# One stretch of 128 sorted edges for two neighbouring nodes in place of one of 64 for each node

**Profiler page.** How to read it: one execution, slowest core, us unless ns; L and a number is a source line. 1 busy time by engine, 2 the same in 40 slices (tenths; PEclk the granted TensorE clock), 3 DMA queues, 4 the chain that set the end, 5 groups by cost and what they waited for, 6 DMA issues and landing times.

```text
span 1820.1 us, 36476 instructions
## 1 busy us (share of the span) xinstructions
PE 1647.2 (91%) x13554; PEld 1452.7 (80%) x13554; DVE 1308.1 (72%) x2669; ACT 1131.6 (62%) x2030; POOL 132.0 (7%) x127
## 2 busy tenths in 40 slices
PE   0555699999999999999979999999999999999998
PEld 0343488888888888888869999888888888888887
DVE  4966978888988889888587777855555555555554
ACT  5744755566656665565357776766666666666664
POOL 5574200000000000000110000000000000000000
PEclk9876599999999999999999999999999999999999
DMA  7554466656756566665730111000000000000000
GB/s 209 173 155 133 100 118 117 132 110 121 138 111 128 112 124 132 116 123 116 153 104 13 45 33 33 30 13 13 1 13 13 1 13 12 1 13 12 1 13 12
DMA packets 365118, 136.89 MB, mean 75 GB/s; under 512 B 322903, under 2 KB 360847, under 8 KB 364972
## 3 DMA queue, kind: packets, MB, share of 16 engines
q1 hardware_dynamic: 359372, 118.31, 30.3%
q0 software_dynamic: 5600, 16.44, 3.1%
HBM read 43.10 MB, written 12.92 MB: 31 GB/s over the span
## 4 chain that ended last, share of the span: by engine, by line
PE 78%; DVE 7%; DMA 4%; POOL 3%; ACT 3%; issue 3%; SPq 1%; ACTq 0%; DVEq 0%
PE psum L1077 27%; PE psum L995 26%; PE psum L1091 15%; PE psum L978 7%; DMA turned<-counts 2%; POOL win L612 2%; DMA x_sb<-in_x_dram 2%; POOL blk_i L604 1%; DVE hot_lo L1421 1%; DVE hot_hi L1421 1%; ACT vring L787 1%; DVE h_lo L1573 1%; SPq L508 1%; ACT counts L772 1%; PE psum L1017 1%
## 5 line engine op out<-in xcount | busy, mean ns | idle before, releaser
L995 PE MATMUL psum<-vring,turned 128*128 128x258 f16 x4452 | 594.6, 274 | 12.6 <-DVE acc L1433 6.1
L772 ACT ACTIVATE counts<-psum 128x392 bf16<-128x392 f32 x800 | 375.3, 496 | 278.7 <-PE psum L978 271.4
L1573 DVE TENSOR_TENSOR h_lo<-relu_out,h_hi 128x512 fp32r<-128x512 f32 (+1 forms) x416 | 272.5, 660 | 322.4 <-ACT h_hi L855 320.3
L853 ACT ACTIVATE relu_out<-psum,bn_cols 128x512 f32<-128x512 f32 (+1 forms) x416 | 314.9, 757 | 283.2 <-PE psum L1077 282.8
L995 PEld LDWEIGHTS psum<-vring,turned 128*128 128x128 bf16 x4452 | 409.5, 98 | 67.4 <-issue 10.8
L855 ACT ACTIVATE h_hi<-psum,bn_cols 128x512 fp32r<-128x512 f32 (+1 forms) x416 | 312.5, 751 | 0.0
L1433 DVE TENSOR_TENSOR acc<-acc,psum 128x774 f32<-128x774 f32 (+1 forms) x221 | 204.6, 929 | 110.5 <-PE psum L995 108.4
L978 PE MATMUL psum<-hot_hi,hot_lo 128*128 128x98 bf16 x3200 | 248.6, 212 | 36.3 <-ACT counts L772 27.5
L1421 DVE TENSOR_TENSOR hot_lo<-wide_lo,iota_lo 128x1024 bf16<-128x1024 bf16 x400 | 273.9, 685 | 1.5 <-ACT wide_hi L779 1.5
L978 PEld LDWEIGHTS psum<-hot_hi,hot_lo 128*128 128x128 bf16 x3200 | 208.3, 100 | 64.0 <-DVE hot_hi L1421 22.6
L1421 DVE TENSOR_TENSOR hot_hi<-wide_hi,iota_hi 128x800 bf16<-128x800 bf16 x400 | 227.5, 569 | 0.0
(11 more groups left out here) (172 smaller groups left out, 1654.0 us busy)
## 6 DMA issues: line engine op xcount, KB each, us to landing
values_scratch<-vs SPq DMA_DIRECT2D x7, 906.5 KB, 5.9
x_sb<-in_x_dram SPq DMA_DIRECT2D x7, 896.0 KB, 9.5
vring<-values_scratch SPq DMA_DIRECT2D x24, 258.0 KB, 2.9
xn<-in_x_dram SPq DMA_DIRECT2D x10, 512.0 KB, 3.8
out_dram<-acc SPq DMA_DIRECT2D x10, 512.0 KB, 3.4
turned<-counts SPq DMA_TRANSPOSE x318, 2.7
w_raw<-in_L_ffn_W_dram SPq DMA_DIRECT2D x16, 256.0 KB, 5.0
w_raw<-in_L_ffn_Wo_dram SPq DMA_DIRECT2D x8, 256.0 KB, 5.8
```

Source lines behind the costliest of these rows:

```text
L772: act.activation(counts[par][:, :, u * UC:(u + 1) * UC], src, ACT.Copy).then_inc(cnt_ps_free, 1)
L853: act.activation(relu_out[layer][m][:, 0:n * P], psum[:, 2 * layer + m, 0:n * P], ACT.Relu, bias=shift, scale=scale)
L995: last = pe.matmul(psum[:, 2 + SUM_N * ((slot + par) % 2) + r, 0:VW], turned_of(tile, par, first + r), vring[par][tile // 2][:, tile % 2, ...
L1573: dve.tensor_tensor(h[1][:, m, 0:n * P], relu_out[l][m][:, 0:n * P], h[0][:, m, 0:n * P].bitcast(f32), ALU.subtract).then_inc(h_ready[l], 1)
```

**Old kernel.**

| | before |
|---|---|
| median of 3 runs | 1820.73 us (1819.59 to 1822.02) |
| profiled execution | 1821.73 us, span 1820.1 us |
| PE / DVE / ACT / POOL busy | 91% / 72% / 62% / 7% |
| granted TensorE clock, mean | 0.963 |
| first one-hot operations of the second stage | about 182 us |
| last sums of the second stage | about 936 us |

**Reference program.**

```python
x = x + gnn(layernorm(x), [src, dst])
x = x + ffn(layernorm(x))

# gnn: row, col = src, dst
neigh = x[col]
w = sigmoid(relu(neigh @ W1 + b1) @ W2 + b2)
num = segment_sum(neigh * w, row, num_segments=6250)
den = segment_sum(w, row, num_segments=6250)
out = where(den > 0, num / maximum(den, 1e-12), 0)

# ffn: batch norm and relu behind the first two layers
w = softmax(mean(x, 0) @ Wr + br)          # x is [1, 6250, 256] here
h = relu(bn1(einsum('bfd,edh->bfeh', x, W1) + b1))
h = relu(bn2(einsum('bfeh,ehk->bfek', h, W2) + b2))
y = einsum('bfed,fe->bfd', einsum('bfeh,ehd->bfed', h, Wo) + bo, w)
```

**Change tried.** A partition now stands for two neighbouring nodes (2p and 2p+1 of a block of 256), so there are 25 columns of searches and not 50, and each window has 128 edges and one more. The relative node (0, 1, or 2 for edges beyond) times 49 is added to the high part of `src`. The blocks of all columns have buffers of their own and are gathered at once. The check of the order stands behind all coarse counts. The loads of `dst` for that check and of the first two groups of `x` are issued ahead of the small weights. The lists are turned inside the loop over the seven groups, and not behind it; a factor `keep` for the fallback is put on the counts, and the values' own power of two comes with the row. The last group of counts has 64 columns, not 128: it holds 64 pairs of nodes.

```diff
-NT2 = 2 * NPAIR
-SLOT = 64
-WIN = SLOT + 1
+SLOTS = P
+WIN = SLOTS + 1
-NSG = NT2 // SG
+NSG = NPAIR // SG
-BLK_BUFS = 4
+BLK_BUFS = NSG
+TAIL_C = (NT * P - (NPAIR - 1) * 2 * P) // 2
+TAIL_B = NPAIR - 1
+TAIL_NU = TAIL_C // UC
+TOTAL_NU = TAIL_B * NU + TAIL_NU
+TOTAL_NCG = TAIL_B * NCG + TAIL_C // CG
...
-        def stream(at, steps, per_pair, ahead):
+        def stream(q, at, steps, per_pair, ahead):
             for i in range(2 * per_pair * at // steps, 2 * per_pair * (at + 1) // steps):
-                yield divmod(i + ahead, per_pair)
+                later, step = divmod(i + ahead, per_pair)
+                b = 2 * known(q) + 2 + later
+                if b < TAIL_B or b == TAIL_B and step < per_pair * TAIL_C // P:
+                    yield 2 * q + 2 + later, later % 2, step
...
+            sp.dma_start(order_i[:, 0:SORT_N], ...
+            load_x(0)
             sp.dma_start(w1_sb[:, :, :], ...
...
+            for lot in range(1, len(STAT_LOTS)):
+                early = (1, 3)[lot - 1]
+                sp.wait_ge(blk_in[early], 16 * SG)
+                load_x(lot)
...
-            pool.iota(node_i[:, :], pattern=[[P, NT2]], base=0, channel_multiplier=1)
+            pool.iota(node_i[:, :], pattern=[[2 * P, NPAIR]], base=0, channel_multiplier=2)
...
-                for g in range(g0, min(g1, BLK_BUFS)):
+                for g in range(g0, g1):
                     fetch_blocks(g)
...
             for g in range(NSG):
                 fetch_windows(g)
-
-                while ahead < NSG and (ahead - BLK_BUFS if ahead < BLK_BUFS + 2 else ahead - 2) <= g:
-                    fetch_blocks(ahead)
-                    ahead += 1
...
 (ScalarE)
+            def take_list(g, k, list_):
+                act.wait_ge(lists_tp, 2 * g + k + 1)
+                act.activation(list_[:, g * SG:(g + 1) * SG, :].rearrange("p t c -> p (t c)"),
+                               psum[:, 6, :].bitcast(bf16)[:, 0:SG * P], ACT.Copy).then_inc(lists_ready, 1)
             for b in range(NG):
                 gate_layer(b)
                 if b + 1 < NG:
                     take_rows(b + 1)
+                if 2 <= b < NSG + 2:
+                    take_list(b - 2, 0, hi_list)
                 gate_exp(b)
+                if 2 <= b < NSG + 2:
+                    take_list(b - 2, 1, lo_list)
...
-            for g in range(NLG):
-                (both lists turned and taken here, behind the loop)
...
-                act.activation(counts[par][:, :, u * UC:(u + 1) * UC], src, ACT.Copy).then_inc(cnt_ps_free, 1)
+                act.activation(counts[par][:, :, u * UC:(u + 1) * UC], src, ACT.Copy, scale=keep[:, :]).then_inc(cnt_ps_free, 1)
...
 (TensorE)
+            for b in range(NG):
+                gate_layer1(b)
+                if b + 1 < NG:
+                    gate_rows(b + 1)
+                if 2 <= b < NSG + 2:
+                    turn_list(b - 2, 0, hi16)
+                gate_layer2(b)
+                if 2 <= b < NSG + 2:
+                    turn_list(b - 2, 1, lo16)
...
 (VectorE)
-                after(dve.tensor_tensor(slot_ok[:, t0:t1, :], dest, node_cmp[:, t0:t1].unsqueeze(2).broadcast_to([P, LG, WIN]), ALU.is_equal))
+                for t in range(t0, t1):
+                    after(dve.tensor_scalar(slot_rel[:, t, :], dest[:, t, :], node_cmp[:, t:t + 1], 2.0, ALU.subtract, ALU.min))
...
-                if b in (1, 3, 5):
-                    fill_slots(b // 2)
+                if 1 <= b < NSG + 1:
+                    fill_slots(b - 1)
...
-            fill_slots(3)
-            fill_slots(4)
```

More of the change, by code:

```diff
@@ L19 @@
 E_PAD = (NBLK + 1) * BLK
-FRONT = SLOT
+FRONT = SLOTS
 SORT_P = 125
@@ L126, in program @@
         general_i = sb(stack, "general_i", [P, 1], i32)
-        gate_p2 = sb(stack, "gate_p2", [P, NT2], f32)
-        p2_fold = sb(stack, "p2_fold", [P, NT2], f32)
+        gate_p2 = sb(stack, "gate_p2", [P, NT], f32)
+        keep = sb(stack, "keep", [P, 1], f32)
         lists = ExitStack()
@@ L160, in program @@
         b2_sb = sb(ph1, "b2_sb", [P, 1], f32)
[L161 to L164, removed]
+        node_i = sb(ph1, "node_i", [P, NPAIR], i32)
+        node_id = sb(ph1, "node_id", [P, NPAIR], f32)
+        node_cmp = sb(ph1, "node_cmp", [P, NPAIR], f32)
         less = sb(ph1, "less", [P, 2, BLK], bf16)
-        node_half = sb(ph1, "node_half", [P, NT2], f32)
+        node_half = sb(ph1, "node_half", [P, NPAIR], f32)
         signs = sb(ph1, "signs", [P, 2, BLK], bf16)
[L168 to L174, removed]
+        n_blocks = sb(ph1, "n_blocks", [P, NPAIR], f32)
+        block_f = sb(ph1, "block_f", [P, NPAIR], f32)
+        block_i = sb(ph1, "block_i", [P, NPAIR], i32)
+        n_less = sb(ph1, "n_less", [P, NPAIR], f32)
+        sign_sum = sb(ph1, "sign_sum", [P, NPAIR], f32)
+        row_f = sb(ph1, "row_f", [P, NPAIR], f32)
+        row_i = sb(ph1, "row_i", [P, NPAIR], i32)
         blk_i = [sb(ph1, f"blk_i{i}", [P, SG, BLK], i32) for i in range(2)]
@@ L178, in program @@
         more_blk.close()
[L179 to L183, removed]
+        slot_rel = sb(ph1, "slot_rel", [P, NPAIR, WIN], bf16)
+        slot_hi = sb(ph1, "slot_hi", [P, SG, SLOTS], i32)
+        slot_lo = sb(ph1, "slot_lo", [P, SG, SLOTS], i32)
+        hi16 = sb(ph1, "hi16", [P, NPAIR, SLOTS], bf16)
+        lo16 = sb(ph1, "lo16", [P, NPAIR, SLOTS], bf16)
+        sb(ph1, "blocks_rest", [P, 3200], bf16)
         early = ExitStack()
@@ L192, in program @@
         early.close()
-        win = sb(ph1, "win", [P, NT2, 2 * WIN], i32)
+        win = sb(ph1, "win", [P, NPAIR, 2 * WIN], i32)
         ph1.close()
@@ L293, in program @@
         row_ready = sem("row_ready")
-        win_in = [sem(f"win_in{g}") for g in range(NLG)]
+        win_in = [sem(f"win_in{g}") for g in range(NSG)]
         slots_ready = sem("slots_ready")
@@ L366, in program @@
         v_rows = values.rearrange("(t p) w -> p t w", p=P)
+        v_pairs = values[0:TAIL_B * 2 * P, :].rearrange("(b p two) w -> p b (two w)", p=P, two=2)
+        v_tail = values[TAIL_B * 2 * P:NT * P, :].rearrange("(p two) w -> two p w", two=2)
         def sum_rows(slot):
@@ L410, in chunks @@
                 one(c, c % 2, False, c == N_CHUNK - 1)
[L413 to L417, removed]
         def block_edges(g, j):
-            return blk_i[blk_buf(g)][:, j, :].bitcast(u16).rearrange("p (k two) -> p k two", two=2)[:, :, 0]
+            return blk_i[g][:, j, :].bitcast(u16).rearrange("p (k two) -> p k two", two=2)[:, :, 0]
         def act_counts(g):
@@ L451, in _, with load_x @@
                          allow_slow_non_contiguous=True).then_inc(samp_in, 16)
+            sp.dma_start(order_i[:, 0:SORT_N], dst[FRONT:FRONT + N_EDGES, 0:1].rearrange("(p k) o -> p (k o)", k=SORT_N)).then_inc(order_in, 16)
+            sp.dma_start(order_i[:, SORT_N:SORT_N + 1],
+                         dst[FRONT + SORT_N:FRONT + SORT_N + N_EDGES, 0:1].rearrange("(p k) o -> p (k o)", k=SORT_N)[:, 0:1],
+                         allow_slow_non_contiguous=True).then_inc(order_in, 16)
+            def load_x(lot):
+                for b in range(*STAT_LOTS[lot]):
+                    sp.dma_start(x_sb[:, b * GT:(b + 1) * GT, :], x_tiles[:, b * GT:(b + 1) * GT, :]).then_inc(x_in[lot], 16)
+            load_x(0)
             sp.dma_start(w1_sb[:, :, :], g_w1.rearrange("(k p) h -> p k h", p=P)).then_inc(gate_w_in, 16)
@@ L495, in load_values @@
             def load_values(q, par, tiles):
-                for k in range(-(-tiles // 2)):
-                    n = min(2, tiles - 2 * k)
-                    sp.dma_start(vring[par][k][:, 0:n, :], v_rows[:, bass.ds(QT * q + 2 * k, n), 0:2 * VW]).then_inc(v_in[par], 16)
+                if tiles < QT:
+                    for half in range(2):
+                        sp.dma_start(vring[par][0][half * TAIL_C:(half + 1) * TAIL_C, 0, :], v_tail[half]).then_inc(v_in[par], 16)
+                    return
+                for k in range(2):
+                    sp.dma_start(vring[par][k][:, :, :].rearrange("p two w -> p (two w)").unsqueeze(1),
+                                 v_pairs[:, bass.ds(2 * q + k, 1), :]).then_inc(v_in[par], 16)
             load_values(0, 0, QT)
@@ L519, in body @@
                         n_tiles = 2 if known(q) + 2 < NQ else 1
-                        sp.wait_ge(cnt_ps_free, (2 * q + 3 + which) * NU + 2)
+                        sp.wait_ge(cnt_ps_free, TOTAL_NU + 2 if known(q) + 2 == NQ else (2 * q + 3 + which) * NU + 2)
                         sp.sem_inc(turn_counted, 1)
@@ L603, in fetch_blocks @@
                 for j in range(SG):
-                    pool.indirect_dma_start(out=blk_i[blk_buf(g)][:, j, :], out_offset=None, in_=dst[:, :],
+                    pool.indirect_dma_start(out=blk_i[g][:, j, :], out_offset=None, in_=dst[:, :],
                                             in_offset=bass.IndirectOffsetOnAxis(ap=block_i[:, g * SG + j:g * SG + j + 1], axis=0),
-                                            ).then_inc(blk_in[blk_buf(g)], 16)
```

(113 more changed lines are left out.)

61 lines of the change are left out of this document (22 added, 39 removed).

**Effect.** The edit saved 1.2% of the run time.

The kernel after the change takes 1798.97 us (median, 1797.82 to 1801.49) against 1821.08 us: the ratio is 0.9881, 95% interval 0.9864 to 0.9898, so 22 us less. The time lies in the range that was given (1779 to 1804), but 8 us above the forecast of 1791, and 3 us above the slowest time that the terms of the sum allow (1796, for 25 us less). The profiled execution has a span of 1796.1 us (before 1820.1).

The account below looks back on a forecast made before the run. The prediction took GpSimd issuing gathers to bound the first stage. Gains of 20 to 28 us up to the last values, 2 to 3 behind them and 3 in counts gave 25 to 34, likeliest 30: 1791 us, range 1779 to 1804.

Parts of the forecast that it names:

- the terms of the sum: Whole kernel: gains up to the last values, in the tail and in the last counts, together 25 to 34 us less.
- The first stage is bound by the gathers' issuing: First stage, GpSimd: halving 50 windows and 50 blocks takes about 62 us from a 125 us queue; the gate then ends last.
- The gate's first weighing: Gate, first group on VectorE: with x earlier and fewer coarse counts ahead, starts at 54 to 58 us, not 67.8.
- 18 us for the first group, four of 13 to 14 us, two of some 10 us: Gate's seven groups, from first weighing to last values: these durations, the last two shorter because they normalise nothing.
- the forecast of 144 to 152: End of the gate: last values ready at 144 to 152 us, not 172.5, so 20 to 28 us gained.
- 2 to 3 us of the tail behind the last values come back: Between stages: list fills and transposes go, but the last values' store must land first, so only 2 to 3 us gained.
- Half of the last group's counts is 3 us: Second stage, where TensorE sets the pace: 64 products fewer, at 0.18 us for four, save 3 us.
- Scaling the counts on ScalarE costs nothing on the path: Second stage, ScalarE: putting the factor on the counts adds 0 us to the path.
- The way to the other side that was named, 1826 us: Whole kernel: list turning and scaled counts cost enough to end at 1826 us; slower by over 0.2% had chance 0.03.
- Turning the lists inside the loop, feared at 4 us a group: Gate's loop: three engines wait in turn in every group, some 4 us in each of seven.
- The longer eviction: Counts' copies on ScalarE, second part of the slower case: a scaled count costs ScalarE more than its slack; no separate size.

**Why the prediction was right, and where its sum was off.**

The main cause of the measured gain is that GpSimd issues half as many gathers. An indirect gather takes about 1 us of GpSimd here and 1.25 us from start to start, for half a row as for a whole one. Before the change 100 of them ran from 12 to 168 us, and from 68 to 157 us the chain of waits was made of little else. After it 50 of them were done at 87 us. With every gather of the changed kernel cut into two, the bytes and the searches as they were, the kernel took 1822.3 us where it had taken 1799.0 and the kernel before 1821.1. With one early wait (below) removed from both, it was 1815.1 against 1791.8 us, and in the slower of these two the chain from 40 to 146 us was gathers alone. The 50 gathers are worth 23 us either way. All the rest of the change together, with 100 gathers and without that wait, is worth the 6 us from 1821 to 1815, net of the 5 us that the new factor on the counts costs (below). So neither the fewer bytes of blocks nor the halved number of searches gives the 23 us, and four block buffers in place of five kept nearly all the gain (1802.6 us).

Point by point:

- *The first stage is bound by the gathers' issuing, and halving them lets the gate's pipeline end last.* Right, by these times. In the profile after, no window gather stands in the chain. One reading was off: from 68 to 157 us there stand not 50 windows and 50 blocks but 40 and 25; the 100 are the whole queue.
- *The gate's first weighing (VectorE's first step with the gate of the first group of tiles) moves from 67.8 us to between 54 and 58 us.* This step failed: it came at 63.3 us. The change also put ScalarE's rounding of the experts' output bias ahead of the gate's loop. That bias is loaded behind the last three groups of `x`, which wait for the blocks of the fourth group of columns; it landed at 58.2 us, and VectorE stood idle for 10.4 us. The whole diff and the trace of before would have shown it: before, the bias was loaded from 49.5 us on and rounded at 170.3 us. With the rounding moved behind the first group the weighing came at 55.3 us, inside the forecast, and the kernel took 1791.8 us, 7.1 us less.
- *18 us for the first group, four of 13 to 14 us, two of some 10 us.* The first took 18.0 us, the next four 13.5, 12.0, 11.8 and 13.3, and the last two 9.5 and 7.0 (to the last values). From first weighing to last values it was 85.1 us (104.7 before), where the sum said 90 to 94. This error and that of the start offset each other: the last values came at 148.4 us, in the forecast of 144 to 152, and the agreement is partly luck. Why the groups were shorter than the 13.0 us read before the change is not shown.
- *2 to 3 us of the tail behind the last values come back.* Right: 10.7 us from last values to first one-hot before, 7.2 us after, so 3.5 us, with the store of the last values (5.4 us) in the chain.
- *Half of the last group's counts is 3 us.* Right. From the first sums beside the last group's counts to the end of the sums behind them it was 49.9 us before and 46.9 after. With all columns put back it was 49.7 again, and no eviction stood in the chain there. That kernel took 1804.4 us, 5.4 more by the medians, but the intervals touch, and 1.9 us of it were there ahead of this stretch.
- *Scaling the counts on ScalarE costs nothing on the path.* This failed too. An eviction grew from 496 to 585 ns, 768 times. With the factor left out it was 495 ns and the kernel took 1793.5 us, 5.4 less by the medians; the intervals just overlap, but the stretch from first one-hot to the end of the last long run of sums confirms it, 727.1 us against 733.5. Half of that is ahead of the first sum, where counts alone are made and products and evictions take turns: TensorE waited 10.3 us for evictions there before, 14.4 after, and 10.3 with the factor left out. ScalarE's mean idle time in the second stage hid this: 261 us of waiting for TensorE in the trace of before said that there was slack, and on average there is. The Trainium skill, "ScalarE: Activation LUTs", section "What ACT_TABLE_LOAD costs", states that each [128,1] pointer operand adds about 93 ns to an ACTIVATE. By that figure an eviction of 496 ns would take about 589 ns with the factor, an estimate; the traces agree with 585.

The way to the other side that was named, 1826 us, had two parts. Turning the lists inside the loop, feared at 4 us a group, did not show: the five groups that turn them took 12.0, 11.8, 13.3, 9.5 and 7.0 us. The longer eviction did cost time, as said.

In the sum's own terms, by the traces: 24.1 us up to the last values (20 to 28 forecast), 3.5 behind them (2 to 3), 2.9 for the last group's counts (3), and 6.4 lost to the factor (0). That gives 24.1, where the two traces differ by 24.0 and the medians by 22.1. So the factor is the term that kept the gain under the 25 to 34 us of the sum; the wait for the bias cost 7 to 8 us, and the shorter groups made up for it. The result lies in the range because the range was wider than the sum.

One thing is open. The transposes of the counts took a median of 2.7 us to land before and 3.2 us in the changed kernel and in all six variants of it; from the first sum to the end of the long run the DMA engines were busy 64% of the time before and 72% after, with 123 GB/s in both. No run isolated the cause. Little can hang on it: with the factor left out the second stage, from first one-hot to the end of the long run of sums, is 2.3 us shorter than before, where the last group's counts are worth 2.9.

**What to carry to other kernels.**

Where an engine issues many small gathers, count the instructions and not the bytes: fewer, longer gathers from the same rows were worth 23 us here. Look in a diff for everything that moved ahead of a loop, and ask when its input lands; a load that nobody waited for becomes a wait as soon as its reader moves up. And an engine that idles two fifths of a stage on average may still be on the path in the part of the stage where it and one other engine take turns, so price a longer instruction there and not by the average.

**What the runs showed of the hardware that was not expected.**

- A gather of 256 elements for each partition took 968 ns of GpSimd and one of 512 took 996; for windows it was 1088 and 1013 ns. Half the length saved nothing.
- Copying 392 columns from PSUM on ScalarE took 496 ns with no factor and 585 ns with one from a tile, though the work for each element is the same.
- Three small loads of 8 KB each, issued behind 2.7 MB of `x`, ended 8.2 us after the last was issued (8.7 us in the run with split gathers). Loads of 8 KB ahead of the large ones took 1.7 to 1.9 us in the kernel before; the changed kernel issues the same loads behind the first two groups of `x`, and there they took 3.4 to 4.0 us. That the large loads ahead make the difference is a reading of these numbers; no run isolated it.
